# Four partition-block transposes into place, instead of one transpose and four DMAs, for the probabilities of a softmax attention

## The edit

The compact tile pTc, the four DMAs and their semaphores are gone. VectorE transposes each group of 32 partitions by an instruction of its own straight into its block of pT, after the value matmuls of the batch before have finished; these four instructions signal TensorE directly.

```diff
@@ program, SyncE @@
             if o + 2 >= 0:
                 soft.place_k(step(o + 2))
-            if o >= 0:
-                soft.place_probs(step(o))
...
         soft.place_k(step(NB - 1))
-        soft.place_probs(step(NB - 3))
         soft.store(step(NB - 6))
         for o in (NB - 2, NB - 1):
-            soft.place_probs(step(o))
             soft.store(step(o - 3))
@@ softmax_attention @@
-    pTc = sb("pTc", [P, TT * HB, 32])
...
-    p_moved = [sem(f"a_p_moved{i}") for i in two]
...
-        sc_full=1, sc=1, mx=1, sub=1, ex=1, sm=1, rs=1, pr=1, pT=1, o_full=1, o=1, y_full=1,
+        sc_full=1, sc=1, mx=1, sub=1, ex=1, sm=1, rs=1, pr=1, pT=TT, o_full=1, o=1, y_full=1,
...
-    def place_probs(b):
-        sp.wait_ge(s["pT"].sem, s["pT"].by(b))
-        sp.wait_ge(s["o_full"].sem, s["o_full"].by(b.prev()))
-        for k in range(4):
-            r = slice(32 * k, 32 * k + 32)
-            sp.dma_start(pT[r, k, :, :], pTc[r, :, :]).then_inc(p_moved[b.parity], 16)
-
...
     def values(b):
 
         pe.wait_ge(s["v"].sem, s["v"].by(b))
-        pe.wait_ge(p_moved[b.parity], moved(b))
+        pe.wait_ge(s["pT"].sem, s["pT"].by(b))
         pe.wait_ge(s["o"].sem, s["o"].by(b.prev()))
...
     def turn_probs(b):
 
         dve.wait_ge(s["pr"].sem, s["pr"].by(b))
-        if b.number:
-            dve.wait_ge(p_moved[b.prev().parity], moved(b.prev()))
-        nc.vector.transpose(pTc[:].rearrange("p a k -> p (a k)"), pr[:].rearrange("p a k -> p (a k)")).then_inc(s["pT"].sem, 1)
+        dve.wait_ge(s["o_full"].sem, s["o_full"].by(b.prev()))
+        for k in range(4):
+            r = slice(32 * k, 32 * k + 32)
+            nc.vector.transpose(pT[r, k, :, :].rearrange("p a k -> p (a k)"), pr[r, :, :].rearrange("p a k -> p (a k)")).then_inc(s["pT"].sem, 1)
```

More of the change, by code:

```diff
@@ L1062, in softmax_attention @@
     phase.place_k = place_k
-    phase.place_probs = place_probs
     phase.product_bank = product_bank
```

## What the kernel has to compute

```python
x = L0_attn_x                          # (16, 512, 128)
xn = _layernorm(x, axis=-1)
x = x + _L0_attn_ref(xn, ...) + _L0_ffn_ref(xn, ...)

# inside _L0_ffn_ref, H = 4, HD = 32:
def _mha(x, w, b, ow, ob):
    L, N, _ = x.shape                  # 16, 512
    q, k, v = jnp.split(x @ w.T + b, 3, axis=-1)
    rh = lambda t: t.reshape(L, N, H, HD).transpose(1, 2, 0, 3)
    q, k, v = (rh(q), rh(k), rh(v))
    scores = jnp.einsum('nhld,nhmd->nhlm', q, k) / np.float32(np.sqrt(HD))
    attn = jax.nn.softmax(scores, axis=-1)
    o = jnp.einsum('nhlm,nhmd->nhld', attn, v).transpose(2, 0, 1, 3).reshape(L, N, D)
    return o @ ow.T + ob
y1 = _ln(x + _mha(x, ...), ln1_g, ln1_b)
y2 = _ln(y1 + _moe(y1, ...), ln2_g, ln2_b)   # 8 experts
```

## Baseline

| | before |
|---|---|
| median of 3 runs | 747.35 us (745.33 to 748.55) |
| the profiled execution | 749.64 us, span 747.9 us |
| busy, TensorE matmuls | 670.7 us, 90% |
| busy, VectorE | 611.6 us, 82% |
| busy, ScalarE | 419.8 us, 56% |
| busy, GpSimd | 484.4 us, 65% |
| probability copies pT<-pTc | 64 DMAs of 64 KB, 2.0 us from issue to landing |
| K copies kTm<-kT | 64 DMAs of 64 KB, 3.5 us from issue to landing |

### One profiled run, no edit

One profiled execution on the slowest core, in us unless ns is written; L12 is line 12 of the kernel. 1 busy time (PEld: TensorE's weight loads), 2 busy tenths in 40 slices (PEclk: granted clock), 3 DMA queues, 4 the chain that ended last, 5 costly groups with the idle time before them and its releaser, 6 DMA issues.

```text
span 747.9 us, 24214 instructions
## 1 busy us (share of the span) xinstructions
PE 670.7 (90%) x9048; PEld 426.4 (57%) x9048; DVE 611.6 (82%) x1646; ACT 419.8 (56%) x929; POOL 484.4 (65%) x626
## 2 busy tenths in 40 slices
PE   3778888777598999999999999999999999999994
PEld 2456767555555555655565565556566565555553
DVE  2355758665559899999999999999999999999983
ACT  2456667655364565646665555656556565656641
POOL 5234646656745576686867668686857768685752
PEclk9999999999889899999999999999999999999998
DMA  4466455563021010202020120202022020201000
GB/s 137 137 184 218 133 143 132 136 155 82 18 83 31 15 45 15 59 2 58 2 59 20 41 58 2 58 3 58 2 58 58 4 58 2 58 2 30 16 3 29
DMA packets 48356, 45.01 MB, mean 60 GB/s; under 512 B 3792, under 2 KB 36592, under 8 KB 48240
## 3 DMA queue, kind: packets, MB, share of 16 engines
q1 hardware_dynamic: 47616, 41.96, 20.1%
q10 hardware_dynamic: 624, 1.51, 0.7%
HBM read 22.48 MB, written 12.58 MB: 47 GB/s over the span
## 4 chain that ended last, share of the span: by engine, by line
PE 67%; issue 8%; SPq 6%; DVE 5%; POOL 5%; DMA 4%; ACT 3%; POOLq 0%; ACTq 0%; DVEq 0%
PE bank L1386 13%; PE bank L1286 9%; PE bank L1339 8%; PE bank L1267 7%; PE bank L1314 6%; SPq L722 4%; DMA kTm<-kT 4%; PE bank L1298 3%; ACT xn L866 3%; PE bank L1348 2%; PE bank L1393 2%; PE bank L1301 2%; PE bank L1334 2%; PE bank L1274 2%; DVE acc L1768 2%
## 5 line engine op out<-in xcount | busy, mean ns | idle before, releaser
L1568 POOL TENSOR_SCALAR_AFFINE_SELECT pat<-pat 128x512 f32<-128x512 f32 x256 | 207.7, 846 | 123.7 <-ACT pat L1494 117.4
L1494 ACT ACTIVATE pat<-bank 128x512 f32<-128x512 f32 x256 | 132.2, 603 | 88.8 <-PE bank L1286 87.5
L1386 PE MATMUL bank<-mexp,y1T 128*128 128x512 f32 x256 | 127.4, 612 | 2.1 <-DVE acc L1768 2.0
L1768 DVE SCALAR_TENSOR_TENSOR acc<-bank,w,acc 128x128 f32<-128x128 f32 x448 | 121.4, 340 | 1.1 <-DVE acc L1768 0.6
L1386 PEld LDWEIGHTS bank<-mexp,y1T 128*128 128x128 f32 x256 | 43.5, 189 | 66.9 <-issue 37.8
L1286 PE MATMUL bank<-qm,b_kT 32*32 32x384 f32 (+3 forms) x2048 | 73.2, 448 | 7.6 <-ACT qm L1480 7.6
L1339 PE MATMUL bank<-pat,vm 128*32 128x128 f32 x2048 | 68.8, 275 | 0.0
L1505 ACT ACTIVATE fqT<-bank 128x512 f32<-128x512 f32 x96 | 36.9, 440 | 54.2 <-PE bank L1298 54.2
L1592 POOL TENSOR_TENSOR t<-qn,rope 128x256 f32<-128x256 f32 x64 | 59.1, 953 | 2.5 <-DVE qn L1665 2.5
L1314 PEld LDWEIGHTS bank<-qkv,fk 128*128 128x128 f32 x384 | 47.7, 193 | 21.7 <-issue 21.7
L1339 PEld LDWEIGHTS bank<-pat,vm 128*32 128x32 f32 x2048 | 53.3, 110 | 10.3 <-issue 10.3
(11 more groups left out here) (151 smaller groups left out, 1438.2 us busy)
## 6 DMA issues: line engine op xcount, KB each, us to landing
xs<-x_dram SPq DMA_DIRECT2D x16, 256.0 KB
xn_scratch<-xn SPq DMA_DIRECT2D x16, 256.0 KB
kTm<-kT SPq DMA_DIRECT2D x64, 64.0 KB, 3.5
pT<-pTc SPq DMA_DIRECT2D x64, 64.0 KB, 2.0
y_scratch<-y SPq DMA_DIRECT2D x16, 256.0 KB
b_xs<-x_dram SPq DMA_DIRECT2D x16, 256.0 KB, 4.3
b_xn<-xn_scratch SPq DMA_DIRECT2D x16, 256.0 KB, 4.7
b_y<-y_scratch SPq DMA_DIRECT2D x16, 256.0 KB, 3.4
```

The source lines that it names most:

```text
L1386: nc.tensor.matmul(to[:], y1T[b.parity][:, c * P:(c + 1) * P], mexp[:, half * 512:(half + 1) * 512], start=True, stop=True)\
L1494: nc.scalar.activation(pat[c % 2][:, g * GA:(g + 1) * GA, :].rearrange("p j q -> p (j q)"), src[:], ACT.Square, scale=1.0 / DA).then_inc(s ...
L1568: nc.gpsimd.affine_select(out=heads, in_=heads, compare_op=ALU.is_ge, fill=zero, base=0, pattern=[[0, GA], [1, P]], channel_multiplier=-1) ...
L1768: nc.vector.scalar_tensor_tensor(out=acc[e % 2][:, c, :], in0=src[:, k * D:(k + 1) * D], scalar=w[b.parity][:, c, e:e + 1], in1=prior, op0 ...
```

## On the chip

New time over old: 0.9919, so faster.

The kernel after takes 742.69 us, the kernel before 748.55 us (medians of 20 runs each). The ratio of their times is 0.9919, with a 95% interval of 0.9897 to 0.9941: the change makes the kernel 0.8% faster, some 6 us. One of the 20 executions of the kernel after took 936 us, at a granted clock of 0.65, and the ratio leaves it out.

A forecast was written before the change was run, and what follows sets the result against it. The prediction took a loop through the K copies to bound the first phase's steps. From 747.4 us it took 6 us for the steps and 3 us for the phase's end, giving 738.4; it predicted 739 us, range 729 to 752.

The forecast's parts named there:

- The loop that sets the steps: First phase: steps of roughly 9.5 us set by a loop through the K copies, not by TensorE or VectorE.
- The size of the gain in the steps: Middle of the first phase: 0.5 us less per step from less queue stall and traffic, over some 12 steps, 6 us.
- a fifth of the first phase's recurring traffic goes away: SyncE's queue, first phase: dropping the pT copies removes this traffic, given beside 1.0 to 1.9 us of queue stall.
- the y1 store leaves earlier: SyncE's queue, first phase: the reduced traffic also lets this store go sooner; no size of its own.
- The wait of TensorE for the probabilities: Before the value products: TensorE waited 1.85 us for pT; gain counted in the last steps, 1 us in each of three.
- The end of the phase: Last three steps: probabilities land by four turns (2.8 us) instead of turn, issues and landing (5.1 us); 3 us gained.
- the 2.4 + 2.0 us of the forecast: Last steps of the first phase: four pT issues (2.44 us) and a landing (2.0 us) that the change removes.
- VectorE's price in the steps: First phase: three more turns, 2.1 us a step, cap part of the gain; if VectorE becomes the loop, 760 us (slower: 0.15).
- The prediction's sum of 9.3 us a step: VectorE, first phase: 7.2 us busy per step at its fullest plus 2.1, just inside the old step.
- After the first phase nothing changes: Rest of the kernel: no gain or loss was expected there.
- the expected 739 us: Whole kernel: predicted time, range 729 to 752 us, with chance 0.68 of being faster by over 0.5%.

## Review

### Why the prediction was right in its direction and near in its size

**The main cause.** The kernel is 0.8% faster because the four copies of the probabilities are gone from SyncE's queue. With four copies of 64 KB put back that nobody waits for, the kernel took 748.4 us beside 749.3 before the change; with four copies of 2 KB that nobody waits for, 749.7 us beside 748.0. Both have lost the whole gain in time, the second with next to nothing of the 4 MB moved. What else the change does comes to nothing in sum. Four turns instead of one, with the copies kept, made the kernel 6.2 us slower (755.5 us beside 749.3), all of it in the end of the phase and after. Four turns with four copies that nobody waits for took 748.4 us, 7.1 less: there the products no longer wait for copies after the turns. The probabilities that reach TensorE earlier thus pay for the added turns, and what is left over is the queue's part. The copies of K are issued and land sooner without the others behind them: these two parts of the loop fell from 5.97 to 5.16 us per step, and the step from 9.76 to 8.86 us. That brought 9.0 us over the steady part of the phase, 2.7 of them in the one step that shares the queue with the last expert weights (11.54 us before, 8.86 after).

**The loop that sets the steps** was forecast as it is: K copies land, kT is refilled, x normalized, load and store issued, K copies issued. In the kernels before and after and the six variants of them that were traced, the step less the K issues and their landing is 3.70 to 3.79 us.

**The size of the gain in the steps** was set at 0.5 us over 12 steps, 6 us. It was 0.9 us over ten, 9.0 us in all up to the last normalization. The reason given was in part wrong: "a fifth of the first phase's recurring traffic goes away". Copies with a thirty-second of the bytes made the steps 9.45 us long, full ones that nobody waits for 9.68, both against 8.86 without copies: most of the cost needs no bytes. What was also in the prediction, that the y1 store leaves earlier, fits better: the four issues, 2.4 us, push the y1 store and the expert weights towards the next load and store, and then all of them are in the queue ahead of the next K copies. In the kernel after SyncE had 3.5 us between the y1 store and the next load, with the full copies put back mostly 1 to 2 us. This order is read from the traces; no run moved the store or the weights alone, so it is argued, not shown.

**The wait of TensorE for the probabilities** was counted only for the last steps. In the trace before it also lay on the chain in the middle: in the step from 63 to 75 us the products waited 2.48 us, and the next K projection, behind them in TensorE's order, came late (timeline of the kernel before, TensorE):

```profile
63.16 1.08 PE L786 MATMUL bank<-kTm,qT 128*32 128x128 f32 x32 [0.78 <-DMA kTm<-kT]
66.72 1.08 PE L797 MATMUL bank<-pT,v 128*32 128x128 f32 x32 [2.48 <-issue]
...
73.47 1.02 PE L766 MATMUL bank<-xT,pack_early 128*128 128x512 f32 x2
```

That looked like a rival cause. In the steps it is not the one that counts: with four full copies that nobody waits for, this step was as long (11.93 us, 11.54 before) and the mean was 9.68 us; with small copies the mean was 9.45 us whether the products waited for them or not.

**The end of the phase** was set at 3 us of gain, "four turns" (2.8 us) against one turn, issues and landing (5.1 us). The measured net was 1.4 us, from 9.0 to 10.4 us of lead. The kind of the sum was right, and its net is the difference of two larger terms. Without copies and with one turn the lead grew from 8.8 to 14.6 us there, so taking the copies out is worth 5.8 us; with four turns 4.4 of that are paid back. A part of this can be the clock: from the last normalization to the last y1 store its mean was 0.94 before, 0.90 after and 0.95 without copies and with one turn. An estimate from these: some 11 us at the lower level (1.2 of 2.4 GHz) after and 5 us with one turn, which could be up to 3 of the 4.4 us if TensorE were what counted all the time. Whether it fell by chance or because of the other order of work, no run tells. With one turn in the last three batches alone the kernel took 733.8 us beside 748.0. There the turns stand before the value products: after, those of the last but one batch waited 2.21 us for them, and while both kernels ran at full clock the one with the single turns drew 2.3 us ahead. Before, the same products started 3.9 us after their turn had ended, four issues and a landing later; that is the 2.4 + 2.0 us of the forecast, less what overlapped.

**VectorE's price in the steps** was expected as a cap on the gain. It was not one: VectorE was busy 18.86 of 20 us, and without copies the step was 8.86 us with four turns and 8.94 us with one. The prediction's sum of 9.3 us a step came from the fullest stretch of before; from 60 to 140 us of the kernel after VectorE is busy 74.93 us, which is 8.3 us a step. That the turns would fit into the steps, and that they cost 0.7 us each with 32 partitions as with 128, was right: the four turns added to the kernel before, copies kept, made it 755.5 us beside 749.3, all of it after the last normalization. The Trainium skill says in "VectorE: DVE Perf Modes", section "Why `tensor_reduce` can't reduce along partition axis", that VectorE streams along the free dimension and that each of the 128 partitions is a pipeline of its own. The traces agree: 700 ns for 32 x 512 and 704 ns for 128 x 512.

**"After the first phase nothing changes"** is the step that failed in the sum. The instructions are the same, but the lead went from 10.4 us at the end of the first phase to 12.0 at 260 us, down to 9.0 at 650 us, and to 7.5 at the end. The first and the last of these go with the clock (stretches of the kernel before, then of the kernel after: busy us of PE, PEld, DVE, ACT, POOL; granted clock, DMA share, GB/s):

```profile
200.00:250.00 50.00, 41.25 (x515) 24.85 (x516) 38.73 (x94) 27.10 (x63) 21.05 (x29) 0.83 0.19 54
650.00:710.00 60.00, 58.31 (x855) 34.43 (x854) 56.67 (x138) 35.42 (x81) 45.63 (x57) 1.00 0.06 15
```

```profile
200.00:250.00 50.00, 47.42 (x610) 29.40 (x609) 41.33 (x106) 24.87 (x56) 26.63 (x37) 0.96 0.13 39
650.00:710.00 60.00, 58.30 (x845) 33.99 (x844) 56.21 (x146) 35.40 (x81) 42.21 (x54) 0.97 0.06 15
```

Between 200 and 250 us the granted clock of the kernel before was 0.83 and that of the kernel after 0.96. The kernel after is 10 us ahead there; counted from each kernel's last y1 store to its first residual addition of the second phase (70.9 and 69.3 us) it is 0.90 and 0.93, which by an estimate is 14 and 10 us at the lower level, and that can account for the 1.6 us. In the second stretch, between 650 and 710 us, it is 1.00 and 0.97, the latter with one drop of 3.4 us to the lower level at 699 us. The 3 us between are an even loss of about 0.35 us per batch, at full clock in both, and their cause is open.

So it was partly luck that the expected 739 us came close to 742.7: the steps brought 3 us more, the end of the phase 1.6 us less, and the second phase gave back 3 us that nobody had priced. These three come from one pair of traces, 7.4 us apart; by the medians the gain was 5.9 us where 9 were forecast. The forecast also started from 747.4 us, the median of three runs, and twenty runs gave 748.55.

### What to carry to other kernels

A DMA costs its queue an issue and a place in the order, however few its bytes (copies of 2 KB cost 0.59 us per step here, those of 64 KB 0.82): when a loop closes through a DMA, count the DMAs issued around it, and try a change by putting back dummy copies that nobody waits for. When a change does several things, put each back alone: here a loss of 6.2 us and a gain of 7.1 us nearly cancelled. An engine that is 94% busy need not be the one that sets the step; take work from it and see whether the step moves. Work that a full pipeline hides comes to light when it drains, so the last few rounds may want the other variant: here the changed kernel with one turn instead of four in three of sixteen batches took 733.8 us, not 742.7 (the placing of those probabilities left out, so that it gives the price of the turns alone).

### What the runs showed of the hardware

- A copy of 2 KB on SyncE's queue took 0.6 us to issue and landed after 2.1 us (median), the same as one of 64 KB. The Trainium skill, "DMA: Bandwidth & Descriptors", section "Anatomy of one DMA — SWDGE (gpsimd) path", gives each DMA a fixed part of about 2.0 us and little for bytes of this size; it states this for DMAs issued by GpSimd, and the traces show the same number for those issued by SyncE.
- Four such small copies slowed the K copies issued in the following step: 5.70 us for issues and landing instead of 5.16, nearly all of it in the landing (2.59 us instead of 2.11). Through which part of the queue is open.
- The second phase ran at two or more paces in kernels that have it word for word. Eight of its batches, from the fourth to the twelfth residual addition, took 264.6 us in the kernel before and 264.7 us with one turn and no copies, but 265.8 to 267.2 us in the six kernels that have four turns in all or most batches of the first phase (one trace each). The clock was full in this stretch before and after. The traces show no instruction that became longer, and no run isolates the cause.
